# A third piece sum on TensorE, turned weight rows copied by two engines over four banks, and the last tile's split placed earlier

## What was changed

Piece 3 is summed by TensorE (`row_sum(2)`) and no longer by VectorE. Of the first eight turned halves VectorE copies four and ScalarE four; the last eight use four banks, of which two belong to the transposed tile. The transpose of tile 1 is placed behind the first turning. `pair_sums(2)` moves behind GpSimd's attention loop; the transpose, second input, high part and low part of tile 15 (`LAST`) move to earlier places in groups 1 and 2.

```diff
-        rowsum = [pA[:, 0, :], pA[:, 2, :]]
+        rowsum = [pA[:, 0, :], pA[:, 2, :], pA[:, 1, :]]
         turned = [pA[:, 1, :], pA[:, 3, :], pA[:, 0, :], pA[:, 2, :]]
+        turned_low = [pA[:, 1, :], pA[:, 3, :], pB[:, 0, :], pB[:, 1, :]]
 
         def turned_at(u):
-            return turned[u % 4 if u < KT else u % 2]
+            return (turned if u < KT else turned_low)[u % 4]
+
+        def move_rows(u):
+            half, r = u % 2, TURNS[u // 2]
+            return (wT[:, 4 * half:4 * half + 4, P * r:P * (r + 1)], turned_at(u).rearrange("p (c n) -> p c n", n=P))
...
-        SUMMED = [1, 3, 4, 5, 6, 7, 8, 9]
+        SUMMED = [1, 4, 5, 6, 7, 8, 9]
+        ROWS = [0, 2, 3]
... # SyncE
-                elif m in (5, 7):
-                    wait_summed(sp, m - 4)
+                elif m == 5:
+                    wait_summed(sp, 1)
+                elif m == 7:
+                    sp.wait_ge(row_summed, 3)
... # GpSimd
-                if t == 15:
-                    pair_sums(2)
...
+            pool.wait_ge(lo_ready, LAST - 1)
+            pair_sums(2)
             for g in range(NG + 1):
... # ScalarE
-            for v in range(2):
-                act.wait_ge(row_summed, v + 1)
-                act.activation(acc[v][:, 0:H], rowsum[v], ACT.Copy).then_inc(row_copied, 1)
+            for k, m in enumerate(ROWS):
+                act.wait_ge(row_summed, k + 1)
+                act.activation(acc[m // 2][:, H * (m % 2):H * (m % 2 + 1)], rowsum[k], ACT.Copy).then_inc(row_copied, 1)
...
             turn_out(0)
+            def move_row_half(u):
+                act.wait_ge(w_turned, u + 1)
+                act.activation(*move_rows(u), ACT.Copy).then_inc(wT_ready, 1)
+
+            for u in range(4, KT):
+                move_row_half(u)
             turn_out(1)
-            for n in range(2 * KT):
-                half, r = n % 2, TURNS[n // 2]
-                act.wait_ge(w_turned, n + 1)
-                act.activation(wT[:, 4 * half:4 * half + 4, P * r:P * (r + 1)],
-                               turned_at(n).rearrange("p (c n) -> p c n", n=P), ACT.Copy).then_inc(wT_ready, 1)
+            for u in range(KT, 2 * KT):
+                move_row_half(u)
...
                 if g:
                     hi_of(g - 1, 0)
+                if g == 2:
+                    hi_part(LAST)
+                if g:
                     for u in turned_in[g - 1]:
...
                     silu_of(g, 0)
-                    if g == 2:
-                        hi_part(LAST)
+                if g == 1:
+                    second_input(LAST)
                 if g:
                     hi_of(g - 1, 1)
-                if g == 1:
-                    second_input(LAST)
... # TensorE
             def columns(v, dst):
                 if v < 2:
-                    pe.wait_ge(row_copied, v + 1)
-                    wait_summed(pe, 2 * v + 1)
+                    pe.wait_ge(row_copied, 2 * v + 1)
+                    if v == 0:
+                        wait_summed(pe, 1)
...
-            def row_sum(v):
+            def row_sum(k, ts=range(KT)):    # rowsum[k] from piece ROWS[k], slices ts
...
-                    if u >= 4:
-                        pe.wait_ge(wT_ready, u - 3 if u < KT else u - 1)
+                    if 4 <= u < KT:
+                        pe.wait_ge(wT_by_dve, u - 3)
+                    elif u in (10, 11):
+                        pe.wait_ge(hT1_ready, 2)
+                    elif u >= 12:
+                        pe.wait_ge(wT_ready, u - 7)
...
             row_sum(0)
+            columns(0, colp[:, 0:KT])
             row_sum(1)
-            columns(0, colp[:, 0:KT])
+            row_sum(2, range(0, 5))
+            mask_total_of(0)
+            row_sum(2, range(5, KT))
             columns(1, colp[:, KT:2 * KT])
-            mask_total_of(0)
-            transpose(0, 1)
             for n in range(4):
                 turn_rows(n)
-            pe.wait_ge(wT_ready, KT)
+            transpose(0, 1)
+            pe.wait_ge(wT_by_dve, 4)
+            pe.wait_ge(wT_ready, 4)
             attend(0, 0)
...
                 if g:
                     third(g - 1)
+                if g == 1:
+                    transpose(1, LAST)
...
                 product(five_bank[k], b, w, [(S1, T1)], True, p5_done)
-                if g == 1:
-                    transpose(1, LAST)
                 pe.wait_ge(snap2_ready, g + 1)
... # VectorE
             norm1(1)
-            sum_half(1, 1)
             mask_rows_of(0)
+            for u in range(4):
+                dve.wait_ge(w_turned, u + 1)
+                dve.tensor_copy(*move_rows(u)).then_inc(wT_by_dve, 1)
             for h in range(2):
                 sum_half(2, h)
...
                 if g == 1:
                     lo_part(LAST - 1)
+                if g == 2:
+                    lo_part(LAST)
                 if g:
                     times(g - 1, 1)
...
                     hi_plus(up[1], five_bank[k], snap3).then_inc(up2_ready, 1)
-                    if g == 2:
-                        lo_part(LAST)
                     dve.wait_ge(p4_done, g + 1)
```

More of the change, by code:

```diff
@@ L265, in adaln_kernel @@
         wT_ready = sem("wT_ready")
+        wT_by_dve = sem("wT_by_dve")
         cols1_ready = sem("cols1_ready")
@@ L975, in columns @@
                 for c in range(KT):
-                    rhs = share if v < 2 and c < KT // 2 else one
+                    rhs = share if 2 * v + c // 4 in ROWS else one
                     last = pe.matmul(dst[:, c:c + 1], acc[v][:, P * c:P * (c + 1)], rhs, start=True, stop=True)
@@ L996, in mask_total_of @@
                   .then_inc(mask_total, 1)
-            def row_sum(v):
[L1000 to L1003, removed]
+            def row_sum(k, ts=range(KT)):
+                m = ROWS[k]
+                if ts[0] == 0:
+                    pe.wait_ge(piece_loaded[m], 16)
+                w = mp[m].rearrange("p (t n) -> p t n", t=KT)
+                for t in ts:
+                    last = pe.matmul(rowsum[k], csil[:, t:t + 1].to_broadcast([P, P]), w[:, t],
                                      start=(t == 0), stop=(t == KT - 1))
-                last.then_inc(row_summed, 1)
+                if t == KT - 1:
+                    last.then_inc(row_summed, 1)
             def turn_rows(n):
@@ L1039, in _ @@
                 turn_rows(n)
-            pe.wait_ge(wT_ready, 2 * KT)
+            pe.wait_ge(wT_ready, 2 * KT - 4)
             attend(0, 1)
```

## What the kernel has to compute

```python
mod = (_silu(c) @ wmod).reshape(1, 6, 1, -1)            # c 1x1024, wmod 1024x6144
sa, ca, ga, sb, cb, gb = (mod[:, i] for i in range(6))
ga, gb = clamp_gate(ga), clamp_gate(gb)                 # sign kept, at least 0.25 in size
h = _layernorm(x) * (1 + ca) + sa                       # x 1x2048x1024
w = attn_weight * block_on                              # a 32x32 block is off where its mask sums to 0
x = x + ga * (h @ w.T + bias)                           # w 1024x1024
h = _layernorm(x) * (1 + cb) + sb
gate, up = h @ (gate_w * gate_s).T, h @ (up_w * up_s).T # int32 weights, 2752x1024
x = x + gb * ((_silu(gate) * up) @ (down_w * down_s).T)
```

## Baseline

| what | value |
|---|---|
| median of 3 runs | 1171.25 us (1168.79 to 1171.27) |
| the profiled execution | 1171.43 us, span of its trace 1169.6 us |
| TensorE busy | 1122.1 us, 96% of the span |
| VectorE, ScalarE, GpSimd busy | 56%, 34%, 29% |
| chain that ended last | TensorE 77%, VectorE 10%, DMA 4% |
| mean granted clock of TensorE | 0.987 |
| granted clock, 30 to 40 and 40 to 50 us | 0.67, 0.65 |
| busy share of the DMA engines, each ten us from 10 to 70 | 1.02 to 1.04 |
| granted clock, 330 to 335 and 360 to 370 us | 0.88, 0.90 |
| TensorE busy, 360 to 370 us | 6.31 us |

### One profiled run, no edit

How to read it: one execution, slowest core, us unless ns; L and a number is a source line. 1 busy time by engine, 2 the same in 40 slices (tenths; PEclk the granted TensorE clock), 3 DMA queues, 4 the chain that set the end, 5 groups by cost and what they waited for, 6 DMA issues and landing times.

```text
span 1169.6 us, 13023 instructions
## 1 busy us (share of the span) xinstructions
PE 1122.1 (96%) x4773; PEld 529.4 (45%) x4773; DVE 652.5 (56%) x833; ACT 398.3 (34%) x718; POOL 340.8 (29%) x348
## 2 busy tenths in 40 slices
PE   5799999999988989999999999999999999999998
PEld 2544544545443434444444444444444444444444
DVE  3989957866655677767666666654442222222222
ACT  0322036655454434544544554443330000000000
POOL 1133327447634253434354344431110000000000
PEclk9799899999999999999999999999999999999999
DMA  9993221435344345755565555421644433434320
GB/s 345 401 343 79 73 71 37 108 97 164 135 157 122 99 124 168 186 138 148 131 151 139 147 151 142 107 67 42 255 147 169 151 120 139 149 115 149 106 103 36
DMA packets 88736, 167.10 MB, mean 143 GB/s; under 512 B 18592, under 2 KB 53152, under 8 KB 85984
## 3 DMA queue, kind: packets, MB, share of 16 engines
q1 hardware_dynamic: 77168, 125.88, 34.5%
q0 software_dynamic: 11504, 40.38, 11.5%
HBM read 117.47 MB, written 48.76 MB: 142 GB/s over the span
## 4 chain that ended last, share of the span: by engine, by line
PE 77%; DVE 10%; DMA 4%; issue 3%; POOL 2%; SPq 2%; ACT 1%; DVEq 1%; POOLq 0%; ACTq 0%
PE pA L1082 26%; PE pA L1178 12%; PE pB L1082 12%; PE pB L1178 12%; PE pA L962 11%; DVE work L1295 3%; DMA work<-in_L_wmod 2%; PE pB L951 2%; DMA work<-in_L_ffn_up_w 1%; DVE work L1456 1%; DVE work L1309 1%; SPq L451 1%; DVE work L1293 1%; DVE work L1393 1%; DVE small L1196 1%
## 5 line engine op out<-in xcount | busy, mean ns | idle before, releaser
L1082 PE MATMUL pA<-work 128*128 128x512 f16 x1680 | 380.7, 381 | 12.4 <-ACT work L863 6.3
L1082 PEld LDWEIGHTS pA<-work 128*128 128x128 f16 x1680 | 164.6, 98 | 214.8 <-issue 9.3
L962 PE MATMUL pA<-work 128*128 128x512 f32 x512 | 227.2, 599 | 3.1 <-ACT work L770 2.0
L1082 PE MATMUL pB<-work 128*128 128x512 f16 x752 | 176.2, 379 | 1.7 <-DVE work L1456 1.7
L962 PEld LDWEIGHTS pA<-work 128*128 128x128 f32 x512 | 96.3, 192 | 117.0 <-issue 112.3
L692 POOL DMA_DIRECT2D h_scratch<-work x84 | 64.3, 766 | 287.0 <-DVE work L1470 286.8
L1178 PE MATMUL pA<-work 128*128 128x512 f16 x672 | 147.7, 379 | 0.0
L863 ACT ACTIVATE work<-pA 128x512 f32<-128x512 f32 x126 | 75.1, 596 | 195.2 <-PE pA L1082 195.0
L1178 PE MATMUL pB<-work 128*128 128x512 f16 x630 | 138.4, 379 | 0.0
L1470 DVE SCALAR_TENSOR_TENSOR work<-work 128x512 f16<-128x512 f16 x84 | 69.5, 828 | 107.0 <-ACT work L869 107.0
L746 ACT ACTIVATE work<-pB,small 128x128 f32<-128x128 f32 x256 | 92.6, 477 | 87.4 <-PE pB L951 80.9
(11 more groups left out here) (130 smaller groups left out, 972.2 us busy)
## 6 DMA issues: line engine op xcount, KB each, us to landing
work<-h_scratch SPq DMA_DIRECT2D x16, 1376.0 KB, 6.1
h_scratch<-work POOLq DMA_DIRECT2D x84, 256.0 KB, 3.3
work<-in_L_wmod SPq DMA_DIRECT2D x10, 2048.0 KB, 17.7
work<-in_L_ffn_gate_w SPq DMA_DIRECT2D x84, 128.0 KB, 3.7
work<-in_L_ffn_up_w SPq DMA_DIRECT2D x84, 128.0 KB, 3.7
work<-in_L_ffn_down_w SPq DMA_DIRECT2D x96, 112.0 KB, 2.6
work<-in_L_attn_data SPq DMA_DIRECT2D x16, 512.0 KB, 4.4
x_scratch<-work POOLq DMA_DIRECT2D x16, 512.0 KB, 5.6
```

The source lines that it names most:

```text
L962: last = pe.matmul(pA[:, 2 * par(t) + h, :], hT1[par(t)][:, c, :], wT[:, c, h * H:(h + 1) * H], start=(c == 0), stop=(c == KT - 1))
L1082: last = pe.matmul(ps, w[:, m, c], bc[b][:, mv_, s, c], start=begin, stop=(i == n - 1 and c == KT // 2 - 1 and s == 1), skip_group_check=True)
```

## On the chip

Run time stayed within half a per cent, down by 0.31%.

The changed kernel takes 1166.63 us (median of 16 runs, 1164.72 to 1170.30) against 1170.57 us (16 runs) for the kernel before: ratio 0.9969, 95% interval 0.9958 to 0.9979, a gain of 3.9 us. The forecast was 1162.3 us with a range of 1158.5 to 1167.5, a gain of 8.9: the time is lower, as forecast, but by less than half as much. The profiled execution took 1165.9 us, its span is 1164.1 us. The two profiled executions lie 5.5 us apart (1171.43 and 1165.9), more than the 3.9 us of the medians, so what is read from this pair of traces flatters the change somewhat.

A forecast was written before the change was run, and what follows sets the result against it. TensorE, nearly always busy outside the opening and the FFN seam, was expected to pass gains there to the end: 1171.25 - 1.7 (opening) - 7.2 (seam) = 1162.3 us, range 1158.5 to 1167.5.

The forecast's parts named there:

- 1.7 us from the opening: First weights' handover: 0.5 us from the piece sum off VectorE plus 1.2 from the second turning.
- 7.2 us from the seam: Seam to the FFN: at most 10.7 us from two waits and slow stretches, less 3.5 for a new wait.
- I take 0.5 us from that: Opening: moving one piece sum off VectorE gains only 0.5 us, since transfers are saturated and copies fill the room.
- A gain of 1.2: Opening, second turning: four banks let ScalarE's copies pace it, near 4.8 us, gaining 1.2.
- The first wait: Seam: TensorE's 3.30 us at 333.27 for ScalarE goes once GpSimd's pair sums move behind.
- the second, for the split of tile 15: Seam: TensorE's 3.69 us wait before 367.33 goes by transposing tile 15 three products earlier.
- 2.5 was forecast: Seam, group 2: new wait of about 2.5 us, as ScalarE's tile 15 split stands ahead of the snapshot.
- the 3.5: Seam, group 2: total loss allowed for the new wait of about 2.5 us and part of a slow stretch.
- The strongest way to slower: Early tile 15 split blocks snapshots and VectorE's copies delay the second mask: 1175 us; slower by over 0.2% given 0.06.
- the three blocked snapshots: Seam: ScalarE's and VectorE's early tile 15 split blocks three snapshots in a row, costing more than both old waits.

The follow-up runs named there:

- the seam part alone: Kernel before plus only later pair sums and tile 15's earlier transpose, second input and split; 1164.24 us, ratio 0.9945.
- the opening part alone: Kernel before plus only TensorE's third piece sum, early columns, moved tile 1 transpose, copies on two engines, four banks; 1172.86 us, ratio 1.0017.

## Review

### Why the prediction was wrong: the right seam, the wrong sign of the opening

The forecast was 1.7 us from the opening and 7.2 us from the seam. Measured apart, the seam part alone took 1164.24 us against 1170.31 before (ratio 0.9945), and the opening part alone 1172.86 us (ratio 1.0017). So the seam gave 6.1 us by the medians and 6.4 by the ratio, and the opening lost 2.6 or 2.0; together 3.5 to 4.4, which closes with the 3.9 us measured for the whole (1166.63 against 1170.57 us, ratio 0.9969). The main cause of the outcome is the seam, whose stretch went from 49.56 to 43.29 us. The main cause of the miss is the opening, which was put down as a gain of 1.7 and is a loss: some 4 of the 5 us missing; the seam is about 1.

**"I take 0.5 us from that", for the piece sum taken off VectorE: failed.** The step said that the transfers pace VectorE and that its four copies of turned weight rows only fill the room until piece 4 (the fifth piece) has landed. The estimated landing, 45.5 us, was near (45.69 in the changed kernel's trace). But copies fill room only if their data are there, and they hang on a chain through TensorE that the forecast did not add up. The columns of the first pair (16 small matmuls on the sums of pieces 0 and 1) now stand ahead of TensorE's second row sum and can't start until VectorE has summed piece 1. TensorE waited at that place before too, for piece 2's transfer; what is new is the columns' own time behind the wait, by which that row sum starts 1.3 to 2.9 us later. In the profiled execution of the changed kernel the columns took 1.92 us, and piece 4 began when it landed: nothing lost there, and nothing gained. With the opening part alone they took 3.55, the first mask total (TensorE's sum of the mask by blocks, which VectorE needs before it can mask the weight rows) came at 40.8 us though the mask sums were done by 36.8, VectorE's copies came behind that, and piece 4 began at 49.33 us: 2.1 us later than before, both counted from the start of VectorE's first piece sum. With the columns put back behind the row sums the mask total waited for VectorE alone (0.36 us) and piece 4 began when it landed; with the copies given to ScalarE it did too.

**"A gain of 1.2" from the second turning: right in itself.** It took 4.72 us instead of 6.00 (4.8 forecast). The step that failed is that it would reach the attention behind it. TensorE, relieved of its waits ahead, now stands idle for 4.85 us before the second mask total, and the matmuls behind it take 5.76 us instead of 3.60, which eats the faster turning. With the opening part alone the next attention matmuls start 2.25 us later than before: 2.07 from the late piece 4, 1.19 from slow matmuls (4.79 us), 0.27 in the mask total, less 1.28 from the turning. Five matmuls without use put into the wait brought the 3.60 back. So did giving all copies to ScalarE: TensorE has no wait there, and it starts the next attention matmuls 1.7 us earlier than before, counted from VectorE's first piece sum. That is the gain that the forecast meant, with the third row sum and the four banks kept and only VectorE's copies taken away; at the first f16 product 1.0 of it was left, and the time (1165.24 us) is not separable from the changed kernel's.

**The seam, 7.2 us: right in mechanism, 6.3 in the trace.** The first wait, for GpSimd's sums behind the pair sums, went with its slow stretch, as said; the second, for the split of tile 15, went; a wait of 2.18 us with a slow stretch came in group 2 where 2.5 was forecast. The slow stretch cost 1.85 us in its rows, where about 1 of the 3.5 had been allowed for it. In three traces of related kernels the same wait was followed by nearly full pace (24 matmuls in 5.63 us), a wait of 0.91 us for VectorE came in its place, and the seam was only 0.3 us shorter. That the wait is there has a cause behind the one forecast. ScalarE does sit in tile 15's split waiting for GpSimd (3.52 us), as said. GpSimd in turn began its sums at 347.22 us, because it stood until 346.4 at a store whose data were late, though the tile was ready at about 344.6. With the sums ahead of that store the wait went and the seam became 2.1 us shorter, with ScalarE's split in the same place.

**What stays open.** Counted from VectorE's first piece sum, the first f16 product comes 0.2 to 2.3 us later in the four traces with the changed opening (305.51, 306.01, 306.35 and 306.90 us; 306.35 is the one with the filled wait) than in the two with the old one (305.28 and 304.59), on average 1.25 of the 2.0 to 2.6 us that the times show. The rest may be in when that sum begins, 16.5 to 18.9 us, which eight traces don't tie to a kernel. Nor is it known what sets the clock: waits of one length were followed by slow columns in some executions and not in others.

Behind the seam the changed kernel's trace gives back 1.4 us of its lead on the one before. The opening part alone, with the old seam, loses 1.1 there, and the seam part alone, with the old opening, 1.1, so neither part is the cause. All of it lies at a wait near 420 us for a weight unit's transfer, 2.39 us in the trace before, with full pace behind it, and 2.60, 2.98 and 3.36 in the three others, with a slow stretch. It may be chance in the one trace before.

The strongest way to slower (1175 us) named both parts: VectorE's copies holding up the second mask sum came true, by about 2 us, the three blocked snapshots did not.

### What to carry to other kernels

Before moving work onto an engine "with a gap", write its new instruction order down and follow each wait in it: an engine that works in order passes on the delay of a minor item that must wait (here the columns) to the important one behind it (the mask total). Where TensorE is concerned, count idle time as wait and as possible slow matmuls behind it (2.2 us behind the mask total here); then ask what else would have held it up, for at the seam 1.85 us of slow rows were worth 0.3. Making it arrive earlier at a fixed event buys nothing and may cost the clock. Run the parts of a compound change apart: here the seam part alone (1164.24 us) beats the whole (1166.63).

### What the runs showed of the hardware

TensorE's clock fell after short waits, and not every time. Waits for the sum of piece 1 of 2.13 and 1.67 us were followed by columns of 3.55 and 2.81 us, one of 3.02 by 2.15, and waits of 2.16 and 2.42 by 1.92; behind 2.42 the row sums were slow (13.10 us for 26 records), behind 2.16 they were not (11.40). Where a wait for a transfer was followed by row sums at once, with no columns between, the pace was full each time: 2.87 and 3.09 us with 7.13 us for 16 records, 3.63 with 11.43 for 26. These runs don't tell whether the small columns or something else makes the difference. At the seam waits of 2.18 us were followed by 8.77 us for 32 f16 matmuls in two traces, and waits of 2.19 by 5.63 us for 24 in three (5.34 at full pace).

The granted clock in the ten microseconds from 60 to 70 us, in and behind the 4.85 us wait, was 0.66 in the changed kernel, as a mean over stretches at its two levels of 1.2 and 2.4 GHz (columns of the windows: stretch, length, busy us of PE, PEld, DVE, ACT and POOL, granted clock, DMA share, GB/s):

```profile
60.00:70.00 10.00, 7.84 (x14) 3.60 (x15) 9.00 (x9) 0.00 (x0) 2.95 (x1) 0.66 1.04 390
```

The Trainium skill, in "TensorE: Matmul & The Clock Gate", section "What's actually happening", says that the array's clock has these two values and is set by how busy the engine has lately been. The traces agree: stretches of five microseconds show 1.00 and 0.50 (20 to 25 and 35 to 40 us before the change), and behind the filled wait the matmuls took 3.60 us in place of 5.76. For a forecast this means that a wait of about two microseconds ahead of critical matmuls has two outcomes, and one profile shows only one of them.
